# Boundary blocks transposed by DMA rather than TensorE, and the first layer's pieces shared out anew

**Profile.** One profiled execution on the slowest core, in us unless ns is written; L12 is line 12 of the kernel. 1 busy time (PEld: TensorE's weight loads), 2 busy tenths in 40 slices (PEclk: granted clock), 3 DMA queues, 4 the chain that ended last, 5 costly groups with the idle time before them and its releaser, 6 DMA issues.

```text
span 1423.8 us, 19989 instructions; the slowest of 8 cores (1420.1 to 1423.8 us)
## 1 busy us (share of the span) xinstructions
PE 1370.4 (96%) x6656; PEld 633.6 (44%) x6656; DVE 924.0 (65%) x1329; ACT 194.6 (14%) x297; POOL 154.8 (11%) x136
## 2 busy tenths in 40 slices
PE   2889999999999989999999999998999999999999
PEld 1444444444444444444444444444444444444444
DVE  7957888888778764553654645476856556565571
ACT  2521101001011070010110110116001001011010
POOL 3770000000000071000000000009100000000000
PEclk9999999999999999999999999999999999999999
DMA  9825465564545586655656556366454444344341
GB/s 297 276 52 131 130 169 126 137 156 108 144 126 122 147 145 171 168 152 148 182 136 164 162 139 179 99 190 130 130 137 124 120 130 134 108 126 146 85 140 59
DMA packets 137140, 203.73 MB, mean 143 GB/s; under 512 B 45392, under 2 KB 50512, under 8 KB 135504
## 3 DMA queue, kind: packets, MB, share of 16 engines
q1 hardware_dynamic: 122064, 180.43, 46.5%
q0 software_dynamic: 5760, 5.25, 4.0%
q10 hardware_dynamic: 9216, 16.78, 3.2%
HBM read 182.48 MB, written 16.78 MB: 140 GB/s over the span
## 4 chain that ended last, share of the span: by engine, by line
PE 90%; DVE 3%; issue 2%; ACT 2%; DMA 1%; POOL 1%; SPq 1%; DVEq 0%; ACTq 0%; POOLq 0%
PE ps L816 90%; DVE stats L577 2%; ACT xnT L421 1%; DMA R<-x_in 1%; POOL xnT L499 1%; PE ps L792 1%; ACT xnT L414 0%; DVE mv L583 0%; DMA xnT<-xnT 0%; DVE R L567 0%; SPq L355 0%; SPq L360 0%; SPq L322 0%; DVE xnT L607 0%; DVE mv L587 0%
## 5 line engine op out<-in xcount | busy, mean ns | idle before, releaser
L816 PE MATMUL ps<-ring,xnT 128*128 128x512 bf16 x6144 | 1343.1, 380 | 15.9 <-ACT xnT L421 15.6
L816 PEld LDWEIGHTS ps<-ring,xnT 128*128 128x128 bf16 x6144 | 599.9, 98 | 734.4 <-issue 27.2
L537 DVE TENSOR_TENSOR ring<-ring,S 128x1024 bf16<-128x1024 int16 x256 | 317.8, 1249 | 164.9 <-DMA ring<-qd 164.1
L428 ACT ACTIVATE ps<-bias_sb 128x512 f32<-128x512 bf16 x168 | 100.7, 601 | 1015.4 <-DVE R L567 676.0
L555 DVE TENSOR_TENSOR ring<-wst,bm 128x512 bf16<-128x512 f32 x227 | 145.4, 684 | 92.5 <-PE ps L816 87.5
L545 DVE TENSOR_TENSOR ring<-ring,Z 128x1024 bf16<-128x1024 bf16 x256 | 177.8, 710 | 0.0
L567 DVE SCALAR_TENSOR_TENSOR R<-ps,R 128x512 f32<-128x512 f32 x128 | 84.9, 687 | 94.4 <-PE ps L816 94.4
L577 DVE BATCH_NORM_STATS2 stats<-R 128x6 f32<-128x512 f32 x192 | 126.6, 684 | 8.9 <-DMA R<-x_in 8.5
L499 POOL TENSOR_SCALAR xnT<-R,istd,nmi 128x1024 bf16<-128x1024 f32 x65 | 96.6, 1498 | 127.8 <-PE ps L816 84.1
L565 DVE TENSOR_TENSOR R<-ps,R 128x512 f32<-128x512 f32 x64 | 44.1, 689 | 95.3 <-PE ps L816 95.3
L792 PE MATMUL ps<-idn_sb,xnT 128*128 128x128 bf16 x512 | 42.9, 233 | 34.3 <-ACT xnT L414 18.8
(11 more groups left out here) (14 smaller groups left out, 31.9 us busy)
## 6 DMA issues: line engine op xcount, KB each, us to landing
ring<-qd SPq DMA_DIRECT2D x256, 256.0 KB, 4.7
wst<-wd SPq DMA_DIRECT2D x227, 256.0 KB, 4.7
mk<-md SPq DMA_DIRECT2D x64, 256.0 KB, 7.5
y<-R ACTq DMA_DIRECT2D x64, 256.0 KB, 2.8
R<-x_in SPq DMA_DIRECT2D x12, 1024.0 KB, 23.6
xnT<-wd SPq DMA_DIRECT2D x29, 256.0 KB, 6.6
R<-x_in SPq DMA_DIRECT2D x8, 512.0 KB, 19.9
S<-sd SPq DMA_DIRECT2D x16, 256.0 KB, 2.8
```

The lines of the kernel that those rows point to most:

```text
L428: sc.activation(ps[t][:], bias_sb[:], AF.Identity).then_inc(a_pf, 1)
L537: v.tensor_tensor(w.rearrange("p (a b) -> p a b", a=2), w.bitcast(I16).rearrange("p (a b) -> p a b", a=2), bass.AP(S4, 0, [[512, 128], [0, ...
L816: ins = te.matmul(ps[t][:], xnT[:, t * D + 128 * k:t * D + 128 * (k + 1)], ring[ring_slot(G)][:, 512 * kk:512 * (kk + 1)], start=(k == 0 a ...
```

**Starting point.**

| what | value |
|---|---|
| time, median of 3 runs | 1425.12 us (1424.77 to 1425.2) |
| the profiled execution: its time, its span on the slowest core | 1425.37 us, 1423.8 us |
| TensorE busy | 1370.4 us (96%) |
| VectorE, ScalarE, GpSimd busy | 924.0, 194.6, 154.8 us |
| ScalarE, one piece normalized (L414) | 1238 ns |
| GpSimd, one piece normalized (L499) | 1498 ns |
| ScalarE, VectorE, one transposed piece copied (L421, L607) | 1017, 688 ns |
| VectorE, one chunk times its scale (L537), plus its zero (L545) | 1249, 710 ns |
| TensorE idle, until ScalarE's first piece; until GpSimd's pieces; until ScalarE's copies | 18.8, 13.9, 15.6 us |

**Reference program.**

```python
x = x + 0.5 * ffn(layernorm(x), qweight, scales, scaled_zeros, bias)   # layer 0
x = x + attn(layernorm(x), mask, weight, bias)                         # layer 1
x = x + 0.5 * ffn(layernorm(x), qweight, scales, scaled_zeros, bias)   # layer 2
# ffn:  w = qweight * scales + scaled_zeros (groups of 128);  x @ w.T + bias
# attn: w = weight, 32x32 blocks zeroed where the mask's block is empty;  x @ w.T + bias
# x is (4, 2048, 4096); each weight is 4096 x 4096; no affine part in the layernorm
```

**Patch.** Layer 0: ScalarE normalizes all of block 1, half of blocks 0 and 2, and half of block 7, VectorE the other half of block 7; VectorE copies three of block 7's transposed pieces between the steps of group 2's dequantization. At the boundaries, blocks 0, 2, 4, 5, 6 and 7 are transposed by DMA and only 1 and 3 by TensorE. The rows of those six lie, until transposed, in areas of xnT of other blocks, and block 7's in the ring's third area; the order of blocks in the first two groups, the places of early weight tiles, and the waits for them follow from that. Cut to its core:

```diff
-        return 6 + i if i < 8 else (0, 1, 16, 17, 14, 15, 12, 0)[i - 8]
+        return 6 + i if i < 8 else (0, 1, 14, 15, 12, 1, 13, 0)[i - 8]
...
-        return k < 2 and t != 4
-    return t == 0 and k < 2 or t == 7 and k == 1
+        return k < 2 if by_dma(l, t) else k >= 2
+    return t < 2 or k < 2 if t < 3 else t == 7 and k >= 2
+
+
+def by_dve(l, t, k):
+    return l == 0 and t == 7 and k < 2
 
 
 def by_pool(l, t, k):
-    return not by_act(l, t, k)
+    return not by_act(l, t, k) and not by_dve(l, t, k)
 
 
 def by_dma(l, t):
 
-    return l > 0 and t % 2 == 0
+    return l > 0 and t not in (1, 3)
...
-    return by_pe(l, t, k) and (l == 0 or t == 3 or t in (1, 7) and k >= 2)
+    return by_pe(l, t, k) and (t < 7 or k == 2 if l == 0 else k < 2)
...
-        return piece(t + 1 if by_dma(l, t) else t, k)
+
+
+
+        if not by_dma(l, t):
+            return piece(t, k)
+        if t == 7:
+            return ring[2][:, 1024 * k:1024 * (k + 1)]
+        return piece(5 + k // 2, 1 + k % 2) if t == 0 else piece({2: 4, 4: 5, 5: 6, 6: 7}[t], k)
...
-        if by_dma(l, t):
-            block_done(eng, l - 1, 7, t + 1)
+        if l == 0:
+            return
+        if t == 0:
+            eng.wait_ge(p_free, 4 * (32 * l - 1))
+        elif t == 2:
+            block_done(eng, l - 1, 7, 4)
+        elif t == 4:
+            block_done(eng, l - 1, 7, 5)
+            if k in (1, 2):
+                eng.wait_ge(s_xt[0][k - 1], 16 * l)
+        elif t == 5:
+            block_done(eng, l - 1, 7, 6)
+            if k in (1, 2):
+                eng.wait_ge(s_xt[0][k + 1], 16 * l)
+            elif l == 1 and k == 0:
+                eng.wait_ge(v_wm, 13)
+        elif t >= 6:
+            block_done(eng, l - 1, 7, 7)
             if l == 1 and t == 6:
-                eng.wait_ge(v_wm, 12)
-        elif t and by_dma(l, t - 1):
-            eng.wait_ge(s_xt[t // 2][k], 16 * l)
+                eng.wait_ge(v_wm, 15)
...
+                elif G == 66:
+                    sy.wait_ge(s_xt[7][c], 32)
...
-                elif 10 <= i < 14:
+                elif 10 <= i < 12:
...
-                    sy.wait_ge(p_free, 4 * 32)
+                    sy.wait_ge(s_xt[7][w_slot(i) - 2], 16)
...
-            for k in {0: (0, 2, 1, 3), 4: (0, 1, 2, 3)}.get(t, (2, 3, 0, 1)):
+            for k in (0, 2, 1, 3) if t == 0 else (2, 3, 0, 1):
                 normalized(sy, l, t, k)
-                if l == 1 and t == 6:
-                    sy.wait_ge(v_wm, 15)
+                if t >= 4:
+                    sy.wait_ge(s_xt[{4: 2, 5: 4, 6: 5, 7: 6}[t]][k], 16 * l)
                 dst = bass.AP(xnT, t * D + 1024 * k, [[NB * D, 128], [128, 8], [1, 128]])
-                sy.dma_start(out=dst, in_=rows_place(l, t, k), transpose=True).then_inc(s_xt[t // 2][k], 16)
+                sy.dma_start(out=dst, in_=rows_place(l, t, k), transpose=True).then_inc(s_xt[t][k], 16)
...
-                for t in range(0, NB, 2):
+                for t in (0, 2, 4, 5, 6, 7):
...
                 copy_transposed(0, 0)
-                for t in range(1, NB):
+                for t in range(1, 3):
                     scale_of(0, t)
-                    if t > 1:
+                    normalize(0, t)
+                    copy_transposed(0, t)
+                for t in range(3, NB):
+                    scale_of(0, t)
+                    if t > 3:
                         copy_transposed(0, t - 1, (2, 3))
                     normalize(0, t)
-                    copy_transposed(0, t, (0, 1))
-                copy_transposed(0, 7, (2, 3))
+                    if t < 7:
+                        copy_transposed(0, t, (0, 1))
+                copy_transposed(0, 7)
             else:
                 scale_of(l, 1)
+                normalize(l, 1)
                 scale_of(l, 2)
-                normalize(l, 1)
                 normalize(l, 2)
                 scale_of(l, 3)
+                copy_transposed(l, 1)
                 scale_of(l, 4)
-                copy_transposed(l, 1)
+                normalize(l, 3)
                 scale_of(l, 5)
-                normalize(l, 3)
+                copy_transposed(l, 3, (0,))
+                normalize(l, 4)
+                copy_transposed(l, 3, (1,))
                 scale_of(l, 6)
-                copy_transposed(l, 3)
-                normalize(l, 6)
                 normalize(l, 5)
                 scale_of(l, 7)
+                normalize(l, 6)
                 normalize(l, 7)
...
+            if l == 0:
+                g.wait_ge(v_w, DQ_NO[2, 3])
+            if l == 2:
+                g.wait_ge(v_w, DQ_NO[66, 3])
...
+        def normalize(l, t):
+            v.wait_ge(a_nmi, 8 * l + t + 1)
+            for k in range(4):
+                if by_dve(l, t, k):
+                    v.tensor_scalar(rows_place(l, t, k), Rap(t, 1024 * k, 1024), istd[:, t:t + 1],
+                                    nmi[:, t:t + 1], ALU.mult, ALU.add).then_inc(v_xn, 1)
...
-        dequantize(2)
+
+        normalize(0, 7)
+        times_scale(2, 0)
+        copy_transposed(0, 7, (0,))
+        plus_zero(2, 0)
+        copy_transposed(0, 7, (1,))
+        times_scale(2, 1)
+        plus_zero(2, 1)
+        copy_transposed(0, 7, (3,))
+        times_scale(2, 2)
+        plus_zero(2, 2)
+        times_scale(2, 3)
+        plus_zero(2, 3)
...
         boundary(0)
-        for i in range(11, 16):
+        mask_tile(10)
+        mask_tile(11)
+        copy_transposed(1, 3)
+        for i in range(12, 16):
             mask_tile(i)
-        copy_transposed(1, 5)
-        copy_transposed(1, 7)
...
         boundary(1)
-        for c in range(1, 4):
-            times_scale(65, c)
-            if c > 1:
-                plus_zero(65, c - 1)
+        times_scale(65, 1)
+        copy_transposed(2, 3)
+        times_scale(65, 2)
+        plus_zero(65, 1)
+        plus_zero(65, 2)
+        times_scale(65, 3)
         plus_zero(65, 3)
-        copy_transposed(2, 5)
-        copy_transposed(2, 7)
...
         block(1, 0, (0, 2))
         block(1, 1)
-        for t in range(2, 5):
-            block(0, t, (0, t + 1))
-            block(1, t)
-        block(0, 5, (0, 6))
-        block(1, 5, (0, 7), {3: 0, 5: 1, 7: 2})
-        transpose_piece(0, 7, 3)
-        for t in range(6, NB):
+        for t in range(2, 6):
             block(0, t)
-            block(1, t)
+            block(1, t, (0, t + 1))
+        block(0, 6, (0, 7), {3: 0, 7: 1})
+        block(1, 6, (0, 7), {3: 2, 7: 3})
+        block(0, 7)
+        block(1, 7)
         for l in range(3):
             G = 32 * l
             if l:
-                block(G, 0, (l, 1), {0: 2, 2: 3})
-                block(G, 1)
-                block(G, 2, (l, 3))
+                block(G, 0)
+                block(G, 1, (l, 3))
+                block(G, 2)
                 block(G, 3)
                 for t in range(4):
-                    block(G + 1, t, (l, 5) if t == 3 else None)
-                for t in range(4, NB):
-                    block(G, t, (l, 7) if t == 4 else None)
-                for t in range(4, NB):
                     block(G + 1, t)
+                for t in range(4, 7):
+                    block(G, t)
+                block(G + 1, 4)
+                block(G + 1, 5)
+                block(G, 7)
+                block(G + 1, 6)
+                block(G + 1, 7)
             for G in range(32 * l + 2, 32 * l + 32):
                 for t in range(NB):
-                    block(G, t, (l + 1, 1) if G % 32 == 31 and l < 2 and t == 7 else None, {3: 0, 7: 1})
+                    block(G, t, (l + 1, 1) if G % 32 == 31 and l < 2 and t == 7 else None)
```

More of the change, by code:

```diff
@@ L101, in copied_by_act @@
 def copied_by_act(l, t, k):
-    return by_pe(l, t, k) and (l == 0 or t == 3 or t in (1, 7) and k >= 2)
+    return by_pe(l, t, k) and (t < 7 or k == 2 if l == 0 else k < 2)
 def copied_by_dve(l, t, k):
     return by_pe(l, t, k) and not copied_by_act(l, t, k)
[L110 to L114, removed]
 def pieces_normalized(l, t, k, which):
[L119 to L122, removed]
+    return pieces(l, t, k, which)
 def pieces(l, t, k, which):
@@ L132, in tr_bank @@
     if l == 0:
-        return 4 + k if t < 4 else 6 + k % 2 if t > 5 else t + k % (8 - t)
-    return {1: k + 1, 3: (5, 6, 7, 4)[k], 5: k + 4, 7: 5 + k % 3}[t]
+        return 4 + k if t < 4 else t + k % (8 - t)
+    return k + 1 if t == 1 else (5, 6, 7, 4)[k]
 def tr_before(l, t, k):
@@ L217, in build_nc @@
     s_m = [sem(f"mask_in{i}") for i in range(4)]
-    s_wt = [sem(f"wt_in{i}") for i in range(18)]
-    s_xt = [[sem(f"piece_transposed{t}_{k}") for k in range(4)] for t in (0, 2, 4, 6)]
+    s_wt = [sem(f"wt_in{i}") for i in range(16)]
+    s_xt = {t: [sem(f"piece_transposed{t}_{k}") for k in range(4)] for t in (0, 2, 4, 5, 6, 7)}
     s_y = sem("y_out")
@@ L230, in build_nc @@
     v_te = sem("v_piece_copied")
+    v_xn = sem("v_piece")
     v_bn = sem("v_bnstats")
@@ L259, in w_place @@
             return wst[n][:]
```

(36 more changed lines are left out.)

**Forecast.** TensorE was taken to bound the kernel in both places the change touches. The load stage's 7.5 us and 2.5 us at each of two boundaries sum to 12.5 us less, near 1412.5 us, range 1404 to 1422.

**Outcome.** Run time went up by 0.64%.

The changed kernel takes 1434.43 us (median; 1432.53 to 1435.31) beside 1425.16 us for the kernel before: ratio 1.0064, 95% interval 1.0052 to 1.0076. The prediction was 1412.5 us, 1404 to 1422.

A forecast was written before the change was run, and what follows sets the result against it.

The forecast's parts named there:

- its sum: Whole kernel: 7.5 us less in the load stage plus 2 x 2.5 at the boundaries, 12.5 us less.
- The load stage, forecast at 7.5 us less: Layer 0's start: group 2 begins near 85.5 us instead of 93, 7.5 us less, partly a clock that stays up.
- the statistics come no earlier, so the pieces are ready near 76 us: Load stage, block 7: statistics stay at about 73.9 us; ScalarE (2 x 1.24 us) and VectorE have its pieces ready near 76.
- where the prediction had 85.5: Load stage: VectorE's copies between its dequantizing steps end near 82 us, and group 2 begins near 85.5 us.
- The boundaries, forecast at 2.5 us less each: Both layer boundaries: fewer TensorE transposes and copy waits, partly taken back by late block 5 or 7; 2.5 us less each.
- the eight transposed pieces that went: Each boundary: eight of sixteen pieces leave TensorE, 8 x 0.45 = 3.6 us, with some of the waits for copies.
- the chain of DMA transposes: SyncE's queue, boundaries: 24 transposes instead of 16, 1.26 us each, at least 30 us; block 5 or 7 late by 2.
- The prediction's own way to a slower kernel: Boundaries: DMA transposes end near 540 us, hold back groups 34 and 66, cost 6 us each; 1430 us; slower 0.07.
- 7 in 100 for slower: Whole kernel: chance 0.07 of slower by over 0.2%, beside 0.86 for faster and 0.07 for within 0.2%.

**Why the prediction was wrong.**

**The main cause.** The kernel became slower since the change makes layer 2's bias addition on GpSimd wait until VectorE has dequantized group 66, the third group of weights of that layer. With this wait alone taken out, the changed kernel took 1427.2 us instead of 1434.4; the kernel before took 1425.2. Behind the addition, in GpSimd's order, stands the load of the zeros for the second slab; behind these, in VectorE's order, the addition of the first slab; behind that the PSUM bank which TensorE needs for the second slab. On the slowest cores the zeros' load was issued at 1029.7 us instead of 1011.5, and TensorE stood 8.4 us, with a granted clock of 0.88 in the 20 us around that. The step of the prediction that failed is its sum: near 12.5 us less, with a term for the load stage and one for the boundaries' transposes, and none for this wait. It put the wait at nothing without a reason, though the diff shows it. Put into the kernel before, the wait cost only about 3 us. So it is the wait together with two things that the trace shows after it: group 66 comes 7 us later, and halving the bias takes 8.1 us instead of 1.5. Which of the two weighs more was not tried.

**The load stage, forecast at 7.5 us less.** Measured: 0.9. The step that failed is "the statistics come no earlier, so the pieces are ready near 76 us". The statistics were on time, at 71.9 us, but block 7's scale, which ScalarE computes from them, came at 78.4; in the kernel before it came at 73.5, half a microsecond behind the statistics. The prediction had no term between the two. ScalarE computes the scale of a block after its copies of the block before; these wait for TensorE's transposes; and the change moved the transposes of block t+1 from group 0's matmuls of block t to group 1's, 1.7 us of matmuls later in each turn of that loop. The blocks came 7.3 us apart or more instead of 5.7. With the order alone put back the kernel took 1428.9 us, 5.5 us less than as changed. The new load stage with that order, on the old boundaries, took 1419.3 and 1422.1 us, 4 to 7 us less than the kernel before, and group 2 began at about 86 us, where the prediction had 85.5. So the gain was there to be had, somewhat smaller than forecast.

**The boundaries, forecast at 2.5 us less each.** By the prediction's rows the eight transposed pieces that went are worth 3.6 us at each boundary, and it expected the chain of DMA transposes to take back a part. It took back all: without the wait on the bias, and with the same load stage, the kernel with six blocks by DMA took 1423.6 us, with four 1419.3 and 1422.1. At the first boundary block 7 was late by up to 4.9 us, not 2 (by 2.1 to 4.9 us on four of the eight cores, and not at all on the others), and TensorE waited 1.9 to 3.5 us for earlier blocks on all. The median core gained 1.65 us there in the changed kernel, but 0.2 us with the two losses above undone, and single cores lay between 66.0 and 71.2 us in these two kernels, 68.3 and 69.4 in the kernel before. The mechanism was named, the size was off: the 24 transposes took 34.8 us, 1.45 us each, where the prediction took 1.26 us and 30 us.

**The prediction's own way to a slower kernel.** It named 1430 us, from the chain of transposes holding back the weights of groups 34 and 66. Group 66's load was held back, and VectorE idled 16.7 us for it, but most of what this cost came through the wait on the bias that hangs from it: with that wait alone gone, 7.0 of the 8.75 us came back that the second boundary and layer 2 had lost, though VectorE still idled 16.4 us for group 66's load. That the time came out near the 1430 us of this way is luck. At 7 in 100 for slower, the chance was too low: the diff adds several chains of waits, and the price was worked out for one of them.

**What to carry to other kernels.**

A new wait is priced by what stands behind it in the same engine's program, not by the instruction that it delays: here a bias addition whose last sum nothing needed for some 20 us after it was done in the kernel before, with a small load behind it that everything needed. Before an operation is moved between two streams of matmuls, look for a loop that passes through it (scale, rows, transposes, copies, next scale), since every turn pays. And a gain of work taken off the engine that bounds is only kept if what replaces it, here 24 transposes on one queue, ends before that engine asks for it.

**What the runs showed of the hardware.**

Halving the bias on GpSimd (128 x 512, bfloat16) took 1.48 us while VectorE was idle, in the changed kernel without the wait. It took 8.14 us on seven of eight cores of the changed kernel, while VectorE went from chunk to chunk of a dequantization; on the slowest core it ended 1.3 us after VectorE did. VectorE paid too: adding the zeros to a chunk took 1.64 us beside GpSimd's bias addition, in the kernel before, and 0.69 us alone. The Trainium skill's page "SBUF — State Buffer", section "Who interferes with whom", says that VectorE and GpSimd share a pair of ports under an exclusive lock. The trace agrees, with these numbers; that an operation can be put off for the whole of a run of VectorE instructions is what we had not expected.

DMA transposes of 128 x 1,024 bfloat16 (256 KB) went through at 1.45 us each, about 181 GB/s, with the DMA engines' share at 0.97 to 1.09 in these stretches: not the queue alone was full. The Trainium skill's page "DMA: Bandwidth & Descriptors", section "Latency and other measured facts", gives 261 GB/s as a transpose's effective rate with a non-contiguous middle dimension, measured on one kernel, and about 350 to 400 GB/s for the contiguous case; these runs stay below both. The last transpose of the first boundary took 7.9 us to land on the slowest core, with the next weight tiles' loads issued behind it, against 3.3 us as the median.

TensorE's granted clock fell to the lower of its two levels (1.2 of 2.4 GHz) during its longest waits. On the slowest core of the changed kernel it was 1.00 until TensorE stopped at 537 us for block 7, and 0.50 from 542 us, when TensorE resumed, to 546 us, with 5 and 6 matmuls in 2 us where 11 are the full rate. In the wait of 8.4 us it was 0.50 from 1036 us, and so until 1044 us; TensorE had resumed at 1039.6. The cores differed in this: from 537 to 560 us it was 0.85 on the slowest core and 0.93 to 1.00 on the others, and the slowest took 70.3 us over the first boundary where the median took 67.25. That the clock is the reason for the difference is not shown: block 7 was also late by 4.9 us on that core and by less on the others.
